# Two-layer graph attention: steps of three pairs of heads in place of two

### What is the reference?

```python
h = relu(layernorm(x)); h = layernorm(h) * gamma + beta      # layer 0 normalises twice
q, k, v = split(h @ w_qkv.T, 3)                               # 8 heads of 64
scores = where(adj | eye, q @ k.T / 8, -1e9)
x = x + softmax(scores) @ v @ w_out.T + b_out
h = relu(layernorm(x))                                        # layer 1
q, k, v = h @ Wq, h @ Wk, h @ Wv                              # 4 heads of 64
x = x + softmax(where(adj, q @ k.T / 8, -max)) @ v @ Wo + bo
```

### What was edited?

A step now handles three pairs of heads, and two steps make a turn: first both layer-1 pairs of graph n-2 with pair 0 of graph n, then pairs 1 to 3 of graph n. Six PSUM banks hold heads; the attention output goes to the last two of them (`attended = head_bank[4:6]`) and is drained in two parts, of two pairs and of one. Five banks take jobs: two of their own, and the banks of heads 0 to 2. `h0T_hi`, `h0T_lo` and `values0` are doubled. `turn0` stands right ahead of `attend`, `turn1` right behind `turn_probs`, and `out1` comes one turn later. The first two turns and the end are written out; at the end the last products have functions and semaphores of their own.

```diff
-    STEPS = 3
-    HEADS = 4
+    STEPS = 2
+    PAIRS = 3
+    HEADS = 2 * PAIRS
...
+    JOBS = {
+        ("out1", 0): (0, 0, -3), ("v0", 0): (0, 1, 0),
+        ("qk0", 1): (0, 0, 0), ("qk0", 2): (0, 1, 0), ("qk0", 3): (0, 2, 0), ("turn0", 0): (0, 4, 1),
+        ("out0", 0): (1, 0, -1), ("v1", 0): (1, 1, -2), ("turn1", 0): (1, 2, -1), ("v0", 1): (1, 0, 0),
+        ("qk0", 0): (1, 1, 1), ("qk1", 0): (1, 3, -1), ("qk1", 1): (1, 4, -1),
     }
+    OWN = 2
+    BANKS = OWN + 3
...
         head_bank = [bank(f"head{h}") for h in range(HEADS)]
-        attended = bank("attended")
-        jobs = [bank(f"jobs{b}") for b in range(BANKS)]
+        attended = head_bank[4:6]
+        jobs = [bank(f"jobs{b}") for b in range(OWN)] + head_bank[:BANKS - OWN]
...
+        def attended_part(part):
+            return attended[1][:, 0:N] if part else attended[0][:, :].rearrange("p (q n) -> p q n", q=2)
...
+                    turned = latest_step(S - 2, q)
+                    if turned is not None:
+                        pe.wait_ge(probsT_written, heads_to(turned, 2 * q + 1))
+                    if turned != S - 2 and pair_exists(S - 1, q):
+                        pe.wait_ge(scores_taken, heads_to(S - 1, 2 * q + 1))
+                    if q == 2:
+                        wait_if(pe, attn_low, parts_to(S - 2, 1))
+                    wait_job_banks(S, (2 * q, 2 * q + 1))
...
+            for n in range(2, G):
                 S = STEPS * n
                 attend(S - 2)
                 score(S)
-                if n == 1:
-                    job(n, ("out0", 0))
+                job(n, ("out1", 0))
+                if n == 2:
                     job(n, ("qk0", 2))
                 else:
+                    job(n, ("v0", 0))
+                turn_probs(S - 1)
+                if n > 2:
+                    job(n, ("qk0", 1))
                     job(n, ("qk0", 2))
-                    job(n, ("out0", 0))
-                turn_probs(S - 1)
                 job(n, ("qk0", 3))
+                job(n, ("turn0", 0))
                 S = STEPS * n + 1
                 attend(S - 2)
                 score(S)
-                if n > 1:
-                    job(n, ("turn1", 0))
-                job(n, ("v0", 0))
+                job(n, ("out0", 0))
+                job(n, ("v1", 0))
+                turn_probs(S - 1)
+                job(n, ("turn1", 0))
                 job(n, ("v0", 1))
-                if n == 1:
-                    job(n, ("turn1", 0))
-                turn_probs(S - 1)
+                job(n, ("qk0", 0))
                 job(n, ("qk1", 0))
                 job(n, ("qk1", 1))
```

More of the change, by code:

```diff
@@ L42, in clamp, with pair_exists, pairs_to, heads_to @@
         return min(max(g, 0), G)
-    def step_exists(S):
+    def pair_exists(S, q):
         n, u = divmod(S, STEPS)
[L46 to L50, removed]
+        return exists(n - 2) if u == 0 and q < 2 else exists(n)
+    ALL_PAIRS = [(S, q) for S in range(STEPS * LAST_TURN + STEPS) for q in range(PAIRS)
+                 if pair_exists(S, q)]
+    def pairs_to(S, q):
+        return sum(1 for pair in ALL_PAIRS if pair <= (S, q))
+    def heads_to(S, h):
+        return 2 * pairs_to(S, h // 2) - (1 - h % 2 if pair_exists(S, h // 2) else 0)
+    def parts_to(S, part):
+        return sum(1 for pair in ALL_PAIRS if pair[1] in (0, 2) and pair <= (S, 2 * part))
+    def latest_step(S, q):
+        return max((pair[0] for pair in ALL_PAIRS if pair[1] == q and pair[0] <= S), default=None)
     JOBS = {
[3 rows of a table removed]
-    }
-    BANKS = 3
-    WARM = (32, 24, 12)
[4 rows of a table added]
+    }
+    OWN = 2
+    BANKS = OWN + 3
     SPLIT = ("qk0", "qk1", "turn0", "turn1")
     def job_exists(n, j):
-        return exists(n + JOBS[j][1])
-    def bank_jobs_before(n, j):
[L66 to L71, removed]
+        g = n + JOBS[j][2]
+        return exists(g) and not (g == G - 1 and j[0] in ("out0", "turn1", "qk1", "v1", "out1"))
+    def bank_of(j):
+        return JOBS[j][1]
+    ORDER = [(n, j) for n in range(FIRST, LAST_TURN + 1) for j in JOBS if job_exists(n, j)]
+    def put(job, in_front_of):
+        ORDER.remove(job)
+        ORDER.insert(ORDER.index(in_front_of), job)
+    put((0, ("v0", 0)), in_front_of=(0, ("qk0", 3)))
+    put((1, ("v0", 1)), in_front_of=(1, ("turn1", 0)))
+    put((1, ("qk0", 0)), in_front_of=(1, ("turn1", 0)))
+    put((2, ("qk0", 1)), in_front_of=(1, ("turn1", 0)))
+    def bank_jobs_before(n, j):
+        return sum(1 for _, other in ORDER[:ORDER.index((n, j))] if bank_of(other) == bank_of(j))
+    def bank_jobs_before_step(S, b):
+        return sum(1 for n, j in ORDER if bank_of(j) == b and STEPS * n + JOBS[j][0] < S)
     def filled(n, j):
@@ L76, in drained @@
     def drained(n, j):
-        return bank_jobs_before(n, j) + job_exists(n, j)
+        return bank_jobs_before(n, j) + 1
     def splits_before(n, j):
[L80 to L84, removed]
+        return sum(1 for _, (name, _) in ORDER[:ORDER.index((n, j))] if name in SPLIT)
     def wait_if(eng, semaphore, count):
@@ L265, in load_pair @@
                     sp.dma_start(raw[:, k], loaded[:, k]).then_inc(w_loaded[p], 16)
[L267 to L274, removed]
+            sp.dma_start(x_in[:, :, :], x_d[0]).then_inc(x_loaded, 16)
@@ new lines, in _ @@
+            for p in range(PAIRS0):
+                load_pair(p)
+            sp.dma_start(parts[W0_V][0], w0_in[:, :, w0_v]).then_inc(w_loaded[W0_V], 16)
+            sp.dma_start(adj0[:, :, :], adj_d[0]).then_inc(adj0_loaded, 16)
+            sp.wait_ge(relu_written, 1)
+            sp.dma_start(x_in[:, :, :], x_d[1]).then_inc(x_loaded, 16)
+            sp.dma_start(wo0_raw, wo0.rearrange("(k p) c -> p k c", p=P)).then_inc(w_loaded[WO0_ALL], 16)
+            sp.dma_start(w1_raw, w1.rearrange("(k p) c -> p k c", p=P)).then_inc(w_loaded[W1_ALL], 16)
@@ L275, in one_turn @@
+            sp.dma_start(x_again[:, :, :], x_d[0]).then_inc(x_again_loaded, 16)
+            sp.dma_start(adj1[:, :, :], adj_d[0]).then_inc(adj1_loaded, 16)
+            for n in range(1, LAST_TURN + 1):
+                if exists(n + 2):
+                    sp.wait_ge(relu_written, n + 2)
+                    sp.dma_start(x_in[:, :, :], x_d[n + 2]).then_inc(x_loaded, 16)
                 if exists(n + 1):
-                    wait_if(sp, mask0_written, clamp(n + 1))
+                    sp.wait_ge(mask0_written, n + 1)
@@ L286, in one_turn @@
                 if exists(n):
-                    wait_if(sp, residual0_written, clamp(n))
+                    sp.wait_ge(residual0_written, n)
                     sp.dma_start(x_again[:, :, :], x_d[n]).then_inc(x_again_loaded, 16)
-                if exists(n):
-                    wait_if(sp, mask1_written, clamp(n))
+                    sp.wait_ge(mask1_written, n)
                     sp.dma_start(adj1[:, :, :], adj_d[n]).then_inc(adj1_loaded, 16)
[L292 to L298, removed]
@@ L300, in _ @@
-            for n in range(FIRST_TURN, LAST_TURN + 1):
-                one_turn(n)
+                if exists(n - 3) and n < LAST_TURN:
+                    sp.wait_ge(job_drained[bank_of(("out1", 0))], drained(n, ("out1", 0)))
+                    sp.dma_start(out_d[n - 3], y[:, :, :]).then_inc(y_stored, 16)
+            for t in range(T):
+                sp.wait_ge(last_y_written, t + 1)
+                sp.dma_start(out_d[G - 1][:, t, :], last_y[:, t, :]).then_inc(y_stored, 16)
             sp.wait_ge(y_stored, 16 * (G - 1 + T))
@@ L383, in _ @@
             weights_low(W0_V)
-            for h in range(HEADS):
-                normalize(0, h)
             scale0(1)
+            normalize(0, 4)
+            normalize(0, 5)
             normalize(1, 0)
@@ L390, in _ @@
             normalize(1, 2)
+            scale0(2)
             normalize(1, 3)
-            pool.wait_ge(h0T_low, 2)
+            normalize(1, 4)
+            normalize(1, 5)
+            pool.wait_ge(h0_written, 3)
             weights_low(WO0_ALL)
+            normalize(2, 4)
+            pool.wait_ge(h0T_low, 3)
             weights_low(W1_ALL)
-            for n in range(1, G):
+            normalize(2, 5)
+            normalize(3, 0)
+            normalize(3, 1)
+            normalize(3, 2)
+            scale1(0)
+            scale0(3)
+            pool.wait_ge(h1_written, 1)
+            normalize(3, 3)
+            normalize(3, 4)
+            normalize(3, 5)
+            weights_low(WO1_ALL)
+            for n in range(2, G):
                 S = STEPS * n
@@ L399, in _ @@
                 normalize(S, 1)
+                normalize(S, 2)
+                scale0(n + 2)
+                normalize(S, 3)
+                normalize(S, 4)
+                normalize(S, 5)
+                add_bias0(n - 1)
+                add_bias1(n - 2)
+                S = STEPS * n + 1
+                normalize(S, 0)
+                normalize(S, 1)
                 scale1(n - 1)
+                pool.wait_ge(h1_written, n)
```

(249 more changed lines are left out.)

554 lines of the change are left out of this document (249 added, 305 removed), and 3 rows, old and new, of the table JOBS.

### Where does the old version spend its time?

How to read it: one execution, slowest core, us unless ns; L and a number is a source line. 1 busy time by engine, 2 the same in 40 slices (tenths; PEclk the granted TensorE clock), 3 DMA queues, 4 the chain that set the end, 5 groups by cost and what they waited for, 6 DMA issues and landing times.

```text
span 1118.0 us, 28391 instructions
## 1 busy us (share of the span) xinstructions
PE 1107.2 (99%) x9924; PEld 978.5 (88%) x9924; DVE 851.9 (76%) x3046; ACT 825.3 (74%) x2379; POOL 577.9 (52%) x656
## 2 busy tenths in 40 slices
PE   8999999999999999999999999999999999999998
PEld 7789898888888898988888888989888888889887
DVE  7777887777787777877777877778777778777755
ACT  6678677777777786777777777867777777778665
POOL 5755555454545555454545455454545454554543
PEclk9999999999999999999999999999999999999999
DMA  5001101111101111011111011110111110111000
GB/s 177 17 21 35 35 12 27 32 35 34 34 4 34 32 35 35 9 29 32 35 34 27 11 35 32 34 35 9 29 32 35 34 32 6 34 32 35 23 13 21
DMA packets 47772, 34.86 MB, mean 31 GB/s; under 512 B 19472, under 2 KB 46864, under 8 KB 47632
## 3 DMA queue, kind: packets, MB, share of 16 engines
q1 hardware_dynamic: 47344, 33.04, 10.2%
q10 hardware_dynamic: 288, 0.00, 0.0%
HBM read 24.64 MB, written 8.39 MB: 30 GB/s over the span
## 4 chain that ended last, share of the span: by engine, by line
PE 94%; DVE 2%; ACT 1%; POOL 1%; issue 1%; DMA 0%; POOLq 0%; DVEq 0%
PE jobs L1015 47%; PE attended L963 16%; PE head L1007 14%; PE head L990 13%; PE jobs L1087 3%; ACT probs L452 1%; POOL probs L327 1%; DVE probs L639 1%; DMA x_in<-in_x 0%; DVE stats L663 0%; PE jobs L1094 0%; ACT probsT L461 0%; DVE h L712 0%; ACT qk_hi L493 0%; DVE h L697 0%
## 5 line engine op out<-in xcount | busy, mean ns | idle before, releaser
L327 POOL TENSOR_TENSOR probs<-probs,inverse 128x512 f32<-128x512 f32 x384 | 409.6, 1081 | 461.1 <-DVE inverse L650 460.2
L452 ACT ACTIVATE probs<-probs,shift 128x256 f32<-128x256 f32 x768 | 380.7, 499 | 95.1 <-DVE shift L639 95.1
L639 DVE CUSTOM_DVE_ANT_0 probs<-head,mask 128x256 f32<-128x256 f32 x768 | 275.8, 419 | 1.8 <-PE head L990 1.7
L461 ACT ACTIVATE probsT<-head 128x512 f32<-128x512 f32 x384 | 195.9, 592 | 0.5 <-PE head L1007 0.3
L1007 PE MATMUL head<-identity,probs 128*128 128x128 f32 x1536 | 185.4, 273 | 1.4 <-POOL probs L327 1.1
L963 PE MATMUL attended<-probsT,values 128*64 128x256 f32 x1528 | 186.1, 385 | 0.0
L1007 PEld LDWEIGHTS head<-identity,probs 128*128 128x128 f32 x1536 | 171.0, 140 | 8.2 <-POOL probs L327 2.3
L1015 PE MATMUL jobs<-h0T_hi,weights_hi 128*128 128x256 f32 x512 | 152.5, 298 | 0.6 <-issue 0.6
L963 PEld LDWEIGHTS attended<-probsT,values 128*64 128x64 f32 x1528 | 100.9, 136 | 54.7 <-issue 0.5
L452 ACT ACTIVATION_READ_ACCUMULATOR probs<-probs,shift 128x1 f32 x768 | 146.0, 190 | 0.0
L1015 PE MATMUL jobs<-h0T_lo,weights_hi 128*128 128x256 f32 x512 | 144.5, 282 | 0.0
(11 more groups left out here) (92 smaller groups left out, 2453.3 us busy)
## 6 DMA issues: line engine op xcount, KB each, us to landing
x_in<-in_x SPq DMA_DIRECT2D x32, 256.0 KB, 3.1
x_again<-in_x SPq DMA_DIRECT2D x32, 256.0 KB, 3.5
out_x<-y SPq DMA_DIRECT2D x31, 256.0 KB, 2.2
adj<-in_adj SPq DMA_DIRECT2D x64, 64.0 KB, 2.6
weights<-in_w SPq DMA_DIRECT2D x8, 128.0 KB, 3.4
weights<-in_w SPq DMA_DIRECT2D x1, 768.0 KB, 8.1
weights<-in_w SPq DMA_DIRECT2D x1, 512.0 KB, 5.8
weights<-in_wo SPq DMA_DIRECT2D x1, 512.0 KB, 6.7
```

The source lines that it names most:

```text
L327: pool.tensor_tensor(head, head, inverse[:, S % 2, h, :].unsqueeze(2).to_broadcast([P, T, N]), ALU.mult).then_inc(probs_written, 1)
L452: last = act.activation(head, head, ACT.Exp, bias=shift[:, S % 2, h, t:t + 1], scale=-1.0, accum_out=sums[:, S % 2, h, t:t + 1])
L461: act.activation(probsT[:, h, :, :], head_bank[h][:, :].rearrange("p (t n) -> p t n", t=T), ACT.Copy).then_inc(probsT_written, 1)
L639: last = dve.tensor_tensor_reduce(out=probs[:, k, h, t, :], in0=head_bank[h][:, t * N:(t + 1) * N], in1=mask[:, t, :], scale=-SCALE, scala ...
```

### How long did it take before?

| what | us |
|---|---|
| median of 3 runs | 1119.42 (1119.3 to 1119.54) |
| the profiled execution's own time | 1119.7 |
| its span in the profile | 1118.0 |
| TensorE busy | 1107.2 (99%) |
| VectorE, ScalarE, GpSimd busy | 851.9, 825.3, 577.9 |
| one turn: `attend` starts at 499.62 and again at 533.82 | 34.20 |
| start of the last projection product to start of `attend` | 510.97 to 511.19 |
| start of the last score pair to start of the next projection product | 514.47 to 514.69 |
| `out0` drained to `x_mid`; its statistics; their aggregate (VectorE) | 0.69; 0.75; 0.25 |
| `eps_term` and `ln_scale` behind them (GpSimd) | 0.20 and 0.70 |
| `h` of layer 1 (VectorE), beside a GpSimd multiply; without one, near the end | 2.17; 0.75 |
| TensorE busy in 0 to 24, 24 to 58, 1092 to 1118 us | 20.50, 31.37, 21.68 |

### Did it help?

The edit saved 0.59% of the run time.

The changed kernel takes 1112.92 us, median of four runs (1111.84 to 1113.45), against 1119.41 us before (median of four). The ratio is 0.9941, with a 95% interval of 0.993 to 0.9953: 6.5 us or 0.6% faster, where 16 us were forecast. Its profiled execution took 1113.45 us with a span of 1111.7 us.

What follows compares the result with a forecast made beforehand. The prediction took TensorE to bound the kernel, with only the time between its products able to shrink. It summed 1119.4 - 17 + 1 to 1103.5 us, range 1097 to 1113.

Steps and rivals of the forecast that it cites:

- 17 us in the steady turns: 30 steady turns, each shorter by six borders of about 0.095 us (0.57 us of 34.20), give 17 us.
- 1 in the first two: The first two turns perhaps gain one more us from the fewer changes between kinds of work.
- That TensorE bounds the kernel: Middle 1000 us: TensorE busy 999.85 us at full clock, VectorE and ScalarE under 78%; only time between products can shrink.
- Six borders a turn: Changes between kinds of TensorE work, each losing nearly 0.1 us, fall from 14 to 8 a turn, saving 0.57 us.
- The waits in the steady turns for the shared banks and for h of layer 1: Shared banks should drain in time; h1 has a few tenths of a us of slack; 2 us allowed in total.
- The beginning: Written-out beginning, with one pair in its first step: with the end, no net gain, give or take 3 us.

### Why was the prediction right in kind and wrong in size?

**The main cause.** The kernel became 6.5 us faster because each of the 28 steady turns (3 to 30, where the first is turn 0) is about 0.47 us shorter (34.18 to 33.71 us, 13.2 us in all), while the beginning up to turn 3 became 6.5 us longer (89.36 to 95.87 us) and the end 0.35 us longer. 1103.5 us was forecast, in a range of 1097 to 1113; 1112.92 was measured. That this lies just inside the range is luck: the forecast gain was 17 us in the steady turns, 1 in the first two, less 2 for waits, and the gain in the steady turns, the beginning and the waits were all put wrong.

**That TensorE bounds the kernel and that only the changes of work between its products could shrink: right.** It was busy for all of the 943.97 us of those turns after the change, as for all of 957.13 before.

**Six borders a turn at 0.095 us, 0.57 us a turn: mis-sized, and wrongly built.** A turn gave 0.49 us. The first product behind a transpose does hold TensorE 0.20 us in place of 0.12, but that isn't its cost. When the transposes of h0 were split so that each turn had one more such border and no wait, a turn grew by 0.03 us only, since the two transposes that stood alone took 0.07 us each where 24 in a row take 0.106. The transposes of the probabilities show the same: 8 in a group took 0.79 us, 16 took 1.66 or 1.67, 24 took 2.54, so that short groups cost less for each. Before the change the turn's 56 transposes took 5.82 us, after it 6.05. So placing the transposes of h beside other float32 work gave next to nothing. What a dropped step saves lies in the attention products and scores, and the start of the attention products, 0.16 us, was not in the sum at all: sixteen attention products took 1.88 us and twenty-four 2.74, so each start costs 0.16 us beyond its products; the scores' start and end cost 0.21 us, read the same way (1.63 us for 24, 2.34 for 36); and the entry into the attention products 0.09 us. That is 0.46 of the 0.49 us, where four borders at 0.095 us would give 0.38. These prices are estimates by straight lines through two lengths; in the beginning a lone group of eight attention products took 1.09 us (1.02 by the line) and one of twelve score matmuls 0.90 (0.92). I also counted the gain for 30 turns where the trace has 28 steady ones: 0.47 times 28 is 13.2 us, not 17.

**The waits in the steady turns for the shared banks and for h of layer 1, allowed for with 2 us: not there.** No wait comes back in every turn. It is close, though: with the transposes of h0 moved forward by two jobs, TensorE met the bank of head 2 before ScalarE had copied it out, stood 0.57 us in each turn, and the kernel took 1133.84 us.

**The beginning, put at no net gain, give or take 3 us: the main miss.** It lost 6.5 us, of which TensorE's idle time makes 4.36. The trace shows two kinds of loss, and the experiments confirm both.

- The clock. TensorE stood still for 1.7 us in 36 to 40 us and 2.45 us before 74 us; behind each the granted clock fell to half (1.2 GHz), and work that takes 1.5 us took 2.3 and 2.7. With filler transposes in these waits the clock stayed full in the profiled execution and turn 3 started at 93.29 us, 2.6 us earlier; the executions of another kernel with the same beginning, without fillers, took 1.9 us less where the clock stayed full. The Trainium skill, in "TensorE: Matmul & The Clock Gate", section "Part 1: The HAM clock gate", says that the clock gate's ratio is binary, half or full. The trace agrees: slices with a mean of 0.59 or 0.75 hold products 0.21 us apart behind the wait, and products stand 0.12 us apart before and after the fall. The Trainium skill, on the same page ("TensorE: Matmul & The Clock Gate"), in "A second HAM failure mode: psum-queue depth-cycling", tells of a kernel that cycles through PSUM banks and whose clock goes up and down with frequent short pauses between its groups of matmuls. This case agrees in part: the pause of 2.45 us was one for a bank, that of head 0, and the clock fell behind it, but it was a single pause, and the one of 0.52 and 1.17 us was for probabilities that weren't ready.
- Waits for job banks, of which two are the jobs' own where there were three. With the fillers in place, and two banks exchanged for four early jobs, the 2.0 us that the values' projection waits for the drain of the first output product goes, a wait of 1.2 us for h of layer 1 takes part of its place, and turn 3 starts at 91.80 us, 1.5 us earlier still. The kernel then takes 1109.43 us, ratio 0.9909.

**What stays open.** Of the 6.5 us, 4.1 came back; 2.4 did not. They are time in which TensorE has no work of its own: about 8.9 us before turn 3 if the fillers aren't counted, where it was 6.29. Behind which engine it waits is open. A candidate is ScalarE: it was busy without a break from 68 to 76 us in turn 2, where the exponentials of six heads stand ahead of the copies. Letting it copy four heads first only moved the wait of 2.4 us to the next user, and the time stayed at 1113.24 us. That ScalarE is the whole of the rest was not shown.

### What carries over to other kernels?

Price a change of the kind of work on TensorE by whole groups of different length (16 against 24 matmuls of a kind), or by adding one border without a wait; the distance behind a border alone leaves out what the group ahead of it gives back. When a pipeline gets fewer and longer steps, sum its fill apart from its steady turns: in the written-out beginning the busiest engine can stand idle behind the others, and here two pauses of 1.7 and 2.45 us could cost 1.9 us again through the clock. Count the steady turns from the trace, not from the loop.

### What did the hardware show that was not expected?

The clock's fall behind a pause is not a fixed thing (all numbers are those of the profiled executions). With 1.7 us of idle time in 36 to 40 us it fell in the changed kernel (0.59 in the next slice) and in the two with split transposes of h0 (0.64 and 0.63), and stayed at 1.00 in the ones with moved copies and with exchanged banks, which do the same work up to there. With the moved copies it fell behind the following pause of 2.00 us instead (0.62 in 52 to 56 us), while with the fillers a pause of 2.00 us at the same place had no fall behind it (1.00). Of five executions of the kernel with one border more, three had a mean granted clock of 1.000 and took 1111.56 to 1111.78 us, two 0.997 and took 1113.35 and 1113.83 us. A single profile of a kernel with such pauses is therefore uncertain by some 1.9 us.

Two float32 transposes between split products take 0.07 us each, twenty-four in a row 0.106 us.
